# Late weights two pairs later, the first mask product one pair sooner, an earlier tile mix and a reordered last stage in a two-layer graph-attention kernel

### What does this kernel compute?

```python
def _L0_gnn_ref(x, adj_a, adj_b, W_sa, a_sa, W_gcnb, b_gcnb, Wa, ba, Wb, bb):
    attn_a = sigmoid(concatenate([adj_a @ x, x], axis=1) @ Wa.T + ba)
    attn_b = sigmoid(concatenate([adj_b @ x, x], axis=1) @ Wb.T + bb)
    h = x @ W_sa
    s_left, s_right = h @ a_sa[0, :256], h @ a_sa[0, 256:]
    e = where(adj_a != 0, exp(-leaky_relu(s_left[:, None] + s_right[None, :], 0.01)), 0.0)
    x_a = (e / (sum(e, axis=1) + 1e-05)) @ h
    x_b = adj_b @ (x @ W_gcnb) + b_gcnb
    return sigmoid(attn_a * x_a + attn_b * x_b)

def _L1_gnn_ref(x, adj, weight, bias, node_w, edge_w):
    node_att = softmax(x @ node_w, axis=0)
    h = x @ edge_w
    edge_att = softmax(where(adj > 0, h @ h.T, -9e15), axis=1)
    return adj * (node_att * edge_att) @ (x @ weight) + bias

h = maximum(_layernorm(x), 0.0)            # x: 3327 x 256, adj: 3327 x 3327
x = x + _L0_gnn_ref(h, adj, adj, ...)
h = maximum(_layernorm(x), 0.0)
x = x + _L1_gnn_ref(h, adj, ...)
```

### Which lines change?

The maxima of the late weights are taken in pairs 3 to 5 (before: 1 to 3), their scales in pair 6 (4), their high halves in pairs 7 to 9 (5 to 7) and low halves in pairs 8 to 10 (6 to 8); the raw weights lie over ring slots 1 and 2 instead of 0 and 1, so that chunk 0 no longer waits for them and chunk 1 does. `bound` of chunk 0 stands in pair 7 (8), with its exponentials done by pair 6, and the other early exponentials are dealt out anew. GpSimd issues the first seven adjacency loads after tiles 9 and 15 in blocks of four and three, instead of one after each of tiles 9 to 15. Strip 1's tile sums stand one chunk sooner. In the last stage the sum of the node exponentials moves ahead, `max_spread(0)` and the wide half's first two subtractions move ahead of other work, and the output work is reordered.

```diff
-        wall = region(x0, KC * WCOLS, F32).rearrange("p (k c) -> p k c", k=KC)
-        scrap = region(x0 + KC * WCOLS * 4, 2 * D, F32).rearrange("p (q c) -> p q c", q=2)
+        wall = region(x0 + X_BYTES, KC * WCOLS, F32).rearrange("p (k c) -> p k c", k=KC)
+        scrap = region(x0, 2 * D, F32).rearrange("p (q c) -> p q c", q=2)
...
-        LATE_HIGH = (5, 6, 7)
+        LATE_HIGH = (7, 8, 9)
+        LATE_AMAX = 3
...
-        EXP_AT = {4: (0, 0, 2), 5: (0, 2, 3), 6: (0, 3, 4), 7: (0, 4, 6), 9: (1, 6, 9), 10: (1, 9, 11), 11: (2, 11, 14), 12: (2, 14, 16)}
-        BOUND_AT, HIGH_AT, LOW_AT = {8: 0, 11: 1}, {8: 0}, {9: 0}
+        EXP_AT = {4: [(0, 0, 2)], 5: [(0, 2, 5)], 6: [(0, 5, 6)], 9: [(1, 6, 9)], 10: [(1, 9, 11), (2, 11, 12)], 11: [(2, 12, 15)],
+                  12: [(2, 15, 16)]}
+        BOUND_AT, HIGH_AT, LOW_AT = {7: 0, 11: 1}, {8: 0}, {9: 0}
+        FIRST_LOADS = {X_PARTS[1][1] - 1: range(0, 4), X_PARTS[2][1] - 1: range(4, AR)}
...
-        FIRST_OUT = {CPS * (s + 1) + 3 - (s == 0): s for s in range(NS - 1)}
-        SECOND_OUT = {CPS * (s + 1) + 4 - (s == 0): s for s in range(NS - 1)}
+        FIRST_OUT = {CPS * (s + 1) + 3 - (s <= 1): s for s in range(NS - 1)}
+        SECOND_OUT = {CPS * (s + 1) + 4 - (s <= 1): s for s in range(NS - 1)}
...
-                elif k == 0:
+                elif k == 1:
                     act.wait_ge(w_split, len(GROUPS))
...
-                if n == NARROW_END + 8:
+                if n == NARROW_END + 5:
                     act.wait_ge(zneg_ok, 1)
...
-                if 1 <= p < 1 + len(LATE_HIGH):
+                if LATE_AMAX <= p < LATE_AMAX + len(LATE_HIGH):
                     vec.wait_ge(late_w_loaded, 16)
-                    biggest_weight(EARLY + p - 1)
+                    biggest_weight(EARLY + p - LATE_AMAX)
...
                 if k in FIRST_OUT:
+                    for _ in ending:
+                        pass
                     ending, live = tile_sums(UT * FIRST_OUT[k]), True
...
-            exp_low(2)
             less_biggest(3)
             less_biggest(4)
+            exp_low(2)
...
             exp_low(4)
+            less_biggest(7)
             out_norm(2)
             out_norm(3)
-            less_biggest(7)
             exp_low(5)
+            exp_low(6)
             out_low(2)
             out_low(3)
-            exp_low(6)
             exp_low(7)
-            out_rows(2)
-            out_rows(3)
             out_norm(0)
             out_norm(1)
             out_low(0)
             out_low(1)
+            out_rows(2)
+            out_rows(3)
...
             both(0, 1)
             max_turn(0)
+            max_spread(0)
             both(1, 0)
-            max_spread(0)
...
+            both(6, 0)
+            both(6, 1)
+            both(7, 0)
             out_turn(2)
             out_turn(3)
-            both(6, 0)
-            both(6, 1)
+            both(7, 1)
             out_weight(2)
             out_weight(3)
-            both(7, 0)
-            both(7, 1)
```

More of the change, by code:

```diff
@@ L144, in xall @@
             return x_low[:, a:z] if z <= LOW_ROWS else x_high[:, a - LOW_ROWS:z - LOW_ROWS]
-        wall = region(x0, KC * WCOLS, F32).rearrange("p (k c) -> p k c", k=KC)
-        scrap = region(x0 + KC * WCOLS * 4, 2 * D, F32).rearrange("p (q c) -> p q c", q=2)
-        avec = region(x0 + (KC * WCOLS + 2 * D) * 4, 2 * D, F32)
-        assert (KC * WCOLS + 4 * D) * 4 <= (XR - 1) * X_BYTES
+        wall = region(x0 + X_BYTES, KC * WCOLS, F32).rearrange("p (k c) -> p k c", k=KC)
+        scrap = region(x0, 2 * D, F32).rearrange("p (q c) -> p q c", q=2)
+        avec = region(x0 + 2 * D * 4, 2 * D, F32)
+        assert 4 * D * 4 <= X_BYTES and KC * WCOLS * 4 <= (XR - 2) * X_BYTES
         rows = region(0, T * 2 * RW, F16).rearrange("p (t q c) -> p t q c", t=T, q=2)
@@ L187, in build @@
         ident_ok, u_ok, w_amax, amax_mm = sem("ident_ok"), sem("u_ok"), sem("w_amax"), sem("amax_mm")
-        nmx_mm, z_mm = sem("nmx_mm"), sem("z_mm")
+        nmx_mm, z_mm, z_in = sem("nmx_mm"), sem("z_mm"), sem("z_in")
         w_pow2, w_hi, w_split = (sem(n) for n in ("w_pow2", "w_hi", "w_split"))
@@ L364, in _ @@
                 normalise(t)
-                if 16 - AR <= t < 16:
-                    load_adj(t - 16 + AR)
+                if t in FIRST_LOADS:
+                    for k in FIRST_LOADS[t]:
+                        load_adj(k)
             pool.wait_ge(v_loaded, 16)
@@ L477, in _ @@
                         act.wait_ge(slb0_ok, 1)
-                    act.wait_ge(bcol_ok, 1 + (EXP_AT[p][2] > SOON[SLB0_AT][1]))
-                    expo(*EXP_AT[p])
+                    act.wait_ge(bcol_ok, 1 + (EXP_AT[p][0][1] >= SOON[SLB0_AT][1]))
+                    for part in EXP_AT[p]:
+                        expo(*part)
                 if p in HIGH_AT:
@@ L616, in _ @@
             maxima_in(0)
-            for e in range(3, 6):
+            for e in range(3, 7):
                 exponent_high(e)
@@ L621, in _ @@
             out_high(3)
-            for e in range(6, 8):
-                exponent_high(e)
-                exponent(e)
+            exponent_high(7)
+            exponent(7)
             for i in OUTS[:2]:
@@ L878, in _ @@
                     weight_low(EARLY + LATE_HIGH.index(p - 1))
-                if p == 10:
+                if p == 11:
                     vec.wait_ge(w_split, len(GROUPS))
@@ L1119, in _ @@
             biggest(NARROW_END + 9)
+            vec.wait_ge(z_mm, 2)
+            v.tensor_reduce(zsum_all, tr[1][:, 3 * P:4 * P], X, ALU.add).then_inc(z_in, 1)
             biggest(WIDE_END)
@@ L1122, in _ @@
             fold(0, WIDE_END)
-            vec.wait_ge(z_mm, 2)
-            step(v.tensor_reduce(zsum_all, tr[1][:, 3 * P:4 * P], X, ALU.add))
+            negate(0)
+            vec.wait_ge(z_in, 1)
             step(v.reciprocal(zinv, zsum_all))
-            negate(0)
             vec.wait_ge(negm_ok, 2)
@@ L1421, in _ @@
                     nc.tensor.transpose(tr[0][:, 2 * P:3 * P], zmax.broadcast_to([P, P]), ident[:, :]).then_inc(z_mm, 1)
+                if n == WIDE_END:
+                    pe.wait_ge(zexp_ok, 1)
+                    pe.wait_ge(bc_ok, 1)
+                    nc.tensor.transpose(tr[1][:, 3 * P:4 * P], zsum.broadcast_to([P, P]), ident[:, :]).then_inc(z_mm, 1)
                 score(n)
@@ L1468, in _ @@
             both(0, 0)
-            pe.wait_ge(zexp_ok, 1)
-            pe.wait_ge(bc_ok, 1)
-            nc.tensor.transpose(tr[1][:, 3 * P:4 * P], zsum.broadcast_to([P, P]), ident[:, :]).then_inc(z_mm, 1)
             both(0, 1)
             max_turn(0)
+            max_spread(0)
             both(1, 0)
-            max_spread(0)
             both(1, 1)
```

### What does the profiler show before the change?

How to read it: one execution, slowest core, us unless ns; L and a number is a source line. 1 busy time by engine, 2 the same in 40 slices (tenths; PEclk the granted TensorE clock), 3 DMA queues, 4 the chain that set the end, 5 groups by cost and what they waited for, 6 DMA issues and landing times.

```text
span 451.6 us, 10557 instructions; the slowest of 8 cores (449.4 to 451.6 us)
## 1 busy us (share of the span) xinstructions
PE 431.8 (96%) x4083; PEld 377.9 (84%) x4083; DVE 404.0 (89%) x955; ACT 356.2 (79%) x704; POOL 75.2 (17%) x131
## 2 busy tenths in 40 slices
PE   8688989998999999999999999999999999999986
PEld 8677878887878888888888888888888888988774
DVE  1898879989999999999999999999999994858985
ACT  1235789899998999899889898989899843648692
POOL 1136400124424222313010101010100000000000
PEclk9999999999999999999999999999999999999999
DMA  6927400294878595778565656565666210920001
GB/s 179 295 53 108 75 1 2 35 135 54 118 110 131 84 162 99 104 131 126 98 104 89 105 82 104 86 109 89 107 88 113 31 47 25 265 65 0 2 1 38
DMA packets 38530, 41.24 MB, mean 91 GB/s; under 512 B 5680, under 2 KB 29392, under 8 KB 38480
## 3 DMA queue, kind: packets, MB, share of 16 engines
q0 software_dynamic: 16432, 24.93, 39.7%
q1 hardware_dynamic: 21280, 14.69, 11.7%
q10 hardware_dynamic: 768, 0.95, 0.7%
HBM read 61.65 MB, written 3.83 MB: 145 GB/s over the span
## 4 chain that ended last, share of the span: by engine, by line
PE 70%; DVE 15%; ACT 9%; DMA 3%; issue 2%; SPq 0%; DVEq 0%; ACTq 0%
PE acc L1299 28%; PE acc L1311 27%; PE acc L242 4%; DVE work L818 3%; DMA work<-in_w 3%; ACT work L438 3%; DVE yv L805 2%; PE acc L1436 2%; ACT yv L575 1%; ACT work L569 1%; DVE work L764 1%; PE turn L1202 1%; ACT work L456 1%; DVE stats L726 1%; PE acc L1384 1%
## 5 line engine op out<-in xcount | busy, mean ns | idle before, releaser
L1311 PE MATMUL acc<-yv,work 128*128 128x257 f16 x1352 | 168.5, 273 | 2.1 <-DVE work L764 2.1
L1299 PE MATMUL acc<-yv,work 128*128 128x258 f16 x1352 | 169.1, 273 | 1.0 <-DVE mix L948 1.0
L1311 PEld LDWEIGHTS acc<-yv,work 128*128 128x128 f16 x1352 | 130.9, 97 | 20.5 <-DVE work L764 2.7
L1299 PEld LDWEIGHTS acc<-yv,work 128*128 128x128 f16 x1352 | 130.7, 97 | 19.7 <-DVE mix L948 1.3
L438 ACT ACTIVATE work<-work,bcol 128x256 f32<-128x256 f32 x338 | 142.3, 502 | 5.5 <-DVE work L764 5.4
L818 DVE SCALAR_TENSOR_TENSOR work<-work 128x256 f32<-128x256 f32 (+3 forms) x181 | 116.2, 645 | 1.7 <-ACT work L438 1.7
L764 DVE SCALAR_TENSOR_TENSOR work<-work 128x1280 f16<-128x1280 f16 (+1 forms) x65 | 100.0, 1540 | 1.8 <-ACT work L456 1.8
L456 ACT ACTIVATE work<-work 128x1280 f16<-128x1280 f32 (+1 forms) x65 | 84.9, 1307 | 10.4 <-DVE work L818 9.1
L344 POOL DMA_DIRECT2D work<-in_strips x65 | 35.4, 544 | 239.7 <-PE acc L1311 221.1
L242 PE MATMUL acc<-whi,ht 128*128 128x256 f16 (+2 forms) x224 | 39.8, 274 | 5.6 <-DVE ht L752 4.1
L242 PE MATMUL acc<-wlo,ht 128*128 128x256 f16 (+2 forms) x112 | 30.6, 274 | 0.0
(11 more groups left out here) (173 smaller groups left out, 542.7 us busy)
## 6 DMA issues: line engine op xcount, KB each, us to landing
work<-in_strips POOLq DMA_DIRECT2D x52, 320.0 KB, 4.9
work<-in_strips POOLq DMA_DIRECT2D x13, 384.0 KB, 4.7
xin<-in_x SPq DMA_DIRECT2D x13, 256.0 KB, 2.9
work<-h_rows SPq DMA_DIRECT2D x2, 1536.0 KB, 12.3
mask<-in_strips POOLq DMA_DIRECT2D x13, 128.0 KB, 5.3
h_rows<-hparts SPq DMA_DIRECT2D x13, 128.0 KB, 1.8
mask<-in_x SPq DMA_DIRECT2D x2, 768.0 KB, 14.5
mask<-in_strips POOLq DMA_DIRECT2D x13, 80.0 KB, 5.5
```

Source lines behind the costliest of these rows:

```text
L1299: nc.tensor.matmul(bank_a(i)[:, 0:D + 2], a_ring[:, k % AR, j - a, c], yv[:, j, (Y_HI, Y_LO)[q], :], start=(j == 0 and q == 0), stop=(j == ...
L1311: mm = nc.tensor.matmul(bank_w(i)[:, 0:D + 1], x_ring[:, k % XR, q, j - a, c], yv[:, j, (V_HI, V_CROSS)[q], 0:D + 1], start=(j == 0 and q ...
```

### How fast was the old version?

| what | value |
|---|---|
| measured time, median of 3 runs | 453.07 us (453.05 to 454.32) |
| span of the profiled execution, slowest core | 451.6 us (cores 449.4 to 451.6) |
| busy share PE / DVE / ACT / POOL | 96% / 89% / 79% / 17% |
| granted TensorE clock | 1.000 on all cores |
| 140 to 365 us (strips): PE, DVE, ACT busy | 225.00, 221.57, 205.76 of 225 us |
| 410 to 451.6 us (last stage): PE, DVE, ACT busy | 36.33, 32.39, 26.95 of 41.6 us |

### What did the forecast say?

TensorE, busy 96% of the span and never waiting from 140 to 365 us, could gain only in idle stretches outside the strips. Opening 1.3 + mix 0.3 + last stage 1.4 = 3.0 us less, so 450.1 us; range 448.3 to 452.0.

### Faster or slower?

Run time stayed within half a per cent, down by 0.41%.

In 12 runs each, the changed kernel took 452.23 us (median) and the kernel before 453.82 us on the same chips: ratio 0.9959, 95% interval 0.9948 to 0.9971, or 1.9 us (1.3 to 2.4) less. Two of the twelve runs of the changed kernel were disturbed and are left out of the ratio. The forecast, 450.1 us from 453.07, was 3.0 us less, in a range of 448.3 to 452.0. These runs began from 453.82, so the two are compared by the ratio: 0.9959 of 453.07 is 451.2 us (450.7 to 451.8), inside the range.

What follows compares the result with a forecast made beforehand.

Steps and rivals of the forecast that it cites:

- The last stage: After the strips: sooner wide-half exponentials 0.7 us and output products filling the wait before the last turn 0.7 us, together 1.4 us.
- The opening: Before the strips: first mask product a pair sooner ends ScalarE's 2.59 us and TensorE's 0.90 us waits; 1.3 us booked.
- the sooner mix: Tile 2's sums a chunk sooner end TensorE's 1.03 us wait; a new wait replaces most of it; 0.3 us booked.
- this half of the change: Wide half's maxima spread and subtracted first: ScalarE's chain about 1.3 us sooner, TensorE pays about 0.6 us; 0.7 us booked.
- The new output order: At the end: two output products fill TensorE's 0.96 us before the last turn; 0.7 us after the moved row updates' cost.
- the wait for the late weights' maxima: In the opening: TensorE's 1.28 us wait expected again in pair 6, about as long, VectorE still being behind; no gain.
- The opening's gain is kept to the end: From about 70 to 104 us ScalarE and VectorE set the pace and start sooner too, so the 1.3 us is kept.
- The first half: At the mix: tile 2's 1.03 us wait ends, and a wait of about 1 us for chunk 11's low half comes.

### Why was the prediction right in direction and place, and too large by half?

The main cause of the measured 1.9 us is the new last stage: alone on the kernel before it gave a ratio of 0.9969, 1.4 us, and TensorE's time from the first product with the exponentials to its last matmul fell from 32.38 to 30.72 us. The opening added 0.64 us (with it alone the ratio was 0.9986), the sooner mix took 0.2 us away. A gain of 3.0 us was forecast; carried over to the forecast's start of 453.07 us the measured ratio gives 451.2 us, in the upper part of the range of 448.3 to 452.0.

- **The last stage, 1.4 us booked, 1.66 us measured (1.54 with a 0.1 us turn that it moved ahead of the stage).** Right in mechanism and nearly in size. The maxima of the wide half, spread and subtracted first, start ScalarE's chain of exponentials 1.4 us sooner (1.3 forecast), and TensorE pays 0.52 us for the negated maxima (0.6 forecast). With this half of the change alone the stage took 31.66 us, 0.72 us less, or 0.6 us without the moved turn (0.7 booked). The new output order, which puts products of tiles 2 and 3 ahead of the last turn, where TensorE had waited 0.96 us, gave 0.94 us (0.7 booked). It is not that wait alone: the product behind the last turn now waits 0.48 us for the turned rows' low half, and the gain is the net of both. One half was booked too high and the other too low, so the sum is closer than its terms.

- **The opening, 1.3 us booked, 0.64 us measured.** With the first strip's first mask product one pair sooner the wait of 0.90 us for a low half in pair 11 is gone, as forecast. The step that failed is that the wait for the late weights' maxima would come again in pair 6, about as long. It was 1.28 us in pair 4 and became 0.43 us for the maxima and 1.70 us for the scales in pairs 5 and 6. In the profile VectorE's statistics of the last input part (six of some 0.4 us) and the chain of small operations behind them stand just ahead of the scales:

```profile
41.05 1.07 DVE L731 BATCH_NORM_STATS2 stats<-work 128x6 f32<-128x256 f32 x3
...
42.05 0.14 DVE L752 TENSOR_REDUCE amax<-work 128x1 f32<-128x2 f32 x1
42.10 0.74 DVE L731 BATCH_NORM_STATS2 stats<-work 128x6 f32<-128x256 f32 x2
...
44.91 0.17 DVE L705 TENSOR_TENSOR var<-var,tmp 128x6 f32<-128x6 f32 x1
45.11 0.17 DVE L665 TENSOR_SCALAR rstd<-var 128x6 int32<-128x6 int32 x1
45.19 0.55 DVE L781 TENSOR_REDUCE amax_all<-acc 128x3 f32<-128x384 f32 x1
```

  With the late weights put back in their old pairs and all else as changed, the opening took 44.06 us for 44.89, the wait was 1.22 us again, and the ratio to the kernel before was 0.995. So the pairs given to the weights cost 0.83 us (0.64 us of the whole, as the strips then took 0.19 us longer), and without that move the opening gained 1.47 us, close to what was booked. The sooner chunk does not need the move: with the weights' high halves back in pairs 5 to 7 the wait of pair 11 did not return. That the statistics and the small chain are what makes the wait longer is read from the order of the operations and was not tested; four statistics and a chain of the same kind stood some way ahead of the scales before the change too.
  The Trainium skill, "VectorE: DVE Perf Modes", section on the TRN2 errata, says that each operation which reads SBUF pays a fixed extra latency, whatever its size. By that rule, the trace agrees: an operation on 6 columns takes 0.17 us and the next dependent one starts 0.20 us after it (44.91 to 45.11), while a maximum over 512 columns takes 0.68 us (the late weight's at 38.64).

- **The opening's gain is kept to the end.** Right: with the opening alone the strips (345.78 us) and the last stage (32.38 us) were unchanged. From 70 to 104 us before the change ScalarE was busy 32.69 us and VectorE 31.37 of 34 us, and neither took the gain back.

- **The sooner mix, 0.3 us gain booked, 0.2 us loss measured.** The first half held: the wait of 1.03 us before tile 5 went and a wait for chunk 11's low half came, though of 0.30 us and not about 1. What failed is that the sum ended there. It looked at the one wait that the profile showed and not at the next tile in the same place, where tile 7 takes over the banks of tile 4 as tile 5 takes those of tile 2: VectorE, busy 29.86 of the 30 us from 110 to 140 us before the change, has no idle time to give. Counted from the first product with the adjacency, tile 4's mix ended after 79.32 us before and 79.79 us after, 0.47 us later, and TensorE, now there sooner, waits 0.62 us for it before tile 7. Without the sooner mix the changed kernel's strips and scores took 345.89 us instead of 346.08, and with the sooner mix alone on the kernel before they took 346.17 instead of 345.78. The 0.2 us between the two costs is one more wait: with the sooner mix alone, 60.6 us after the first product with the adjacency, TensorE's weight loads wait 0.34 us for VectorE before the first strip's new rows are turned, and in the changed kernel they do not. With the late weights back in their old pairs that wait was there too. Why VectorE comes to it later in those two kernels is open.

Two of the three terms thus had the right sign. The whole was too large because the opening's was twice what came and the mix's had the wrong sign: 1.4 + 1.3 + 0.3 was booked, 1.54 + 0.64 - 0.19 = 1.99 us came, and the measured ratio allows 1.3 to 2.4. That the time still fell into the range owes to its width: the opening's term was 0.7 us and the mix's 0.5 us too high.

### What carries over to other kernels?

Before a step is moved to a later slot, read what else the same engine does in that slot: here six statistics and a chain of dependent small operations stood there, and a wait of 1.3 us became 2.1. Here a wait that ended on an engine with no idle time of its own was moved, not removed, by asking that engine to do the work sooner; look for the next place where the same resource is handed over (here tile 4's banks) before booking the gain. At the end of this kernel reordering paid most, as no later stage could take the gain back: the output order alone, with independent products put into the last wait, was worth 0.94 us.

### What did the runs show of the hardware that was not expected?

The start of a core's work moves more than the change. On core 0 after, TensorE idled 3.36 us before its first projection products at 23.64 us, on core 2 1.41 us before 21.25. The windows of core 0 (length, busy PE, PEld, DVE, ACT, POOL, then granted clock, DMA share, GB/s) show a spell at the lower level of 1.2 GHz within them, those of core 2 none:

```profile
20.00:25.00 5.00, 1.64 (x12) 1.09 (x10) 4.87 (x21) 2.49 (x5) 0.00 (x0) 0.85 0.66 224
25.00:30.00 5.00, 5.00 (x39) 4.10 (x38) 4.55 (x20) 1.85 (x6) 2.24 (x5) 0.81 0.01 5
```

```profile
20.00:25.00 5.00, 3.75 (x34) 3.27 (x35) 4.76 (x22) 1.87 (x4) 0.91 (x2) 1.00 0.40 137
25.00:30.00 5.00, 3.48 (x32) 2.88 (x31) 4.80 (x18) 2.25 (x5) 4.60 (x9) 1.00 0.27 28
```

The drop itself was cheap: core 0's opening was 45.16 us for 44.89, and its next wait for VectorE was 0.33 us where core 2's was 1.52 us, so most of the slower work fell into time that TensorE would have waited. Its span of 450.8 us for 448.2 comes mostly from the later start. Runs of the kernel before show the same spells on some cores, so they are not the change's.

Where nothing waits, the strips go at TensorE's own rate: ten products of 258 columns and ten of 257 take 133.93 - 131.72 = 2.21 us, 110.5 ns each.

```profile
131.72 1.27 PE L1307 MATMUL acc<-yv,work 128*128 128x258 f16 x10
...
133.93 1.27 PE L1307 MATMUL acc<-yv,work 128*128 128x258 f16 x10
```

The Trainium skill, "TensorE: Matmul & The Clock Gate", section "Wait — 56ns, not 53.3ns?", gives columns divided by 2.4 GHz plus about 2.5 ns for one matmul, an estimate of 109.8 ns for 257.5 columns. By that rule, the trace agrees to 0.7 ns. So where nothing waits, reordering has nothing to win in the strips.
